# Attention and a mixture of experts on one core: expert tiles of two sizes, a third weight buffer, and a wait for added rows moved

## The chip, the cores and the metric

The kernel runs on one core of a Trainium2 chip. The metric is the device time of that core in microseconds; lower is better. Before the change the median of three runs is 2133.08 us (2132.16 to 2133.35).

## The reference

32 batches of 256 tokens of 256 channels pass a gated cross attention and then a mixture of 8 experts. Only the second half is touched by the change:

```python
x = hidden_states.reshape(-1, H)                 # 8192 rows of 256
cap = int(1.25 * ((T * K + E - 1) // E))         # 2560
probs = softmax(x @ router_gate)
topw, topi = top_k(probs, 2)                     # two experts a row
topw = topw / (topw.sum(-1, keepdims=True) + 1e-09)
gates = zeros((T, E)).at[arange(T)[:, None], topi].set(topw)
top_g, tok_idx = top_k(gates.T, cap)             # at most cap rows an expert
xe = x[tok_idx]
h = silu(xe @ gate_w) * (xe @ up_w)              # 256 -> 1024, per expert
ye = (h @ down_w) * top_g[..., None]             # 1024 -> 256
out = zeros_like(x).at[tok_idx].add(ye)
```

The result is `x + tanh(g_ffn) * out`. 8192 rows with two experts each are 16384 chosen rows.

## The kernel before

Five engines run programs of their own that wait for one another by semaphores: TensorE (`pe`), VectorE (`dve`), ScalarE (`act`), GpSimd (`pool`, it issues the indirect DMAs) and SyncE (`sp`, it issues all others in order, so a wait of one load holds back all that stand behind it).

The first stage, to about 910 us, is attention, batch by batch. On the way each row is normalised, gets its two experts and gates, and GpSimd scatters it with its row number, both gates and its first expert into the DRAM tensor `slots`, which has a region for each expert. `wsplit` in DRAM holds each expert's weights as float16 pairs (a high and a low part), 3 MB an expert.

The second stage, `tiles`, works through `NT` = 71 tiles of `TS` = 256 rows: each expert's rows are padded to whole tiles, and 64 + 7 is the most that can come out. Three tables in `tabs`, made by VectorE from the counts, say for each tile its expert, its first row in `slots`, and whether its weight buffer must be loaded (the DMA has this as a condition; a skipped load still signals). Tiles alternate between two buffers of everything: weights `wb`, rows `xe`, turned rows `eTh`/`eTl`, output `y`.

A tile on TensorE is 8 chunks of 128 of the 1024 hidden columns. `gate_up(t, c)` makes 12 matmuls (gate and up, three products of high and low parts, two halves of the 256 channels) into a `pair` bank; `down(t, c)` makes 6 (two halves of the rows, three products) into `ctx_ps` or `o_ps`, two chunks later; in chunk 4 `turn_tile` transposes the next tile's rows into `misc`. For each chunk ScalarE does silu (`sg`) and the high part (`hh`), VectorE the product (`h`, L1518) and the low part (`hl`, L1436). Once a tile ScalarE and VectorE make `eTh` and `eTl` (L1431) of the next; VectorE scales the result of the last tile into `y` (L1441, chunk 2) and computes the gates of its rows in eight small steps in chunks 3 to 6 (`gates`, L1485 to L1504). GpSimd then adds the rows of `y` to `out` with two indirect DMAs of 128 rows each (L769). Since a row may stand in two tiles, the adds of a tile start only when those before have landed (`s_add`).

The limits that cut an expert to `cap` rows come from a search of 30 + 14 steps (`search`), one step for each of the first 48 chunks, through VectorE and a small matmul of TensorE. Until it is done no gate is known, so the first `HOLD` = 6 tiles are kept unscaled in `held`; `held_gates` and `scale_held` finish them in tile 6, and GpSimd adds them (L776). `s_add` is also waited for in step 0 of `gates`, as `toki` and `y` of two tiles before must be added by then:

```python
if step == 0:
    if not (isinstance(t.n, int) and t.n < HOLD + 2):
        dve.wait_ge(s_add, 32 * (t.n - 1))
```

All engines run tiles 0 to 6 as straight code and the rest in a loop with a body of two tiles, where `t.n` is a register value.

Of the kernel before, what the change touches and what calls it, by code (L numbers as in the profile page):

```python
# [5 lines left out]
ALU = mybir.AluOpType  # L6
# [11 lines left out]
NT = T * K // TS + E - 1  # L18
HOLD = 6
# [45 lines left out]
class At:  # L65


    def __init__(self, n, half, par):
        self.n, self.half, self.par = n, half, par

    def shift(self, k):
        return At(self.n + k, self.half + (self.par + k) // 2, (self.par + k) % 2)
# [8 lines left out]
def at(n):  # L81
    return At(n, n // 2, n % 2)
# [78 lines left out]
def flamingo_block(nc, x, ctx_kT, ctx, g_xattn, g_ffn, wqkvT, wprojT, b_proj, router_w, gate_w, up_w, down_w, out):  # L161
# [7 lines left out]
    with ctx_stack:  # L169
# [72 lines left out]
        nti = sb("nti", [128, 8], I32)  # L242
        ntf = sb("ntf", [128, 8])
        tend = sb("tend", [128, 8])
        tnum = sb("tnum", [128, NT + 1])
        tcmp = sb("tcmp", [128, NT + 1, 8])
        tcmp2 = sb("tcmp2", [128, NT + 1, 8])
        texp = sb("texp", [128, NT + 1])
        tbase = sb("tbase", [128, NT + 1])
        tscr = sb("tscr", [128, NT + 1])  # L250
        tabs = sb("tabs", [128, 3, NT + 1], I32)
        thr_t = sb("thr_t", [128, NT + 1])
        cut_t = sb("cut_t", [128, NT + 1])
# [36 lines left out]
        wst = sb("wst", [128, 2, 3, 512])  # L290
        wout = sb("wout", [128, 2, 6, 512], F16)
# [4 lines left out]
        with ExitStack() as att_stack:  # L296
            def att(name, shape, dt=F32):
                return att_stack.enter_context(nc.sbuf_tensor(name, shape, dt))

            qst = att("qst", [128, 2, 4, 2, N], F16)  # L300
            kst = att("kst", [128, 2, 4, 2, KP], F16)
            p = att("p", [128, 8, 3, N])

        wb1 = sb("wb1", [128, 4, WPIECE], F16)
        wb = (wb0, wb1)
# [12 lines left out]
        toki = sb("toki", [128, 2, 2], I32)  # L318
# [52 lines left out]
        s_wl = [sem("expert_w0"), sem("expert_w1")]  # L371
# [61 lines left out]
        def tiles(eng, body, chain=None):  # L433
# [10 lines left out]
            with eng.Fori(HOLD // 2, (NT - 1) // 2) as i:  # L444
                for j in (1, 2):
                    if chain:
                        chain.n = 0
                        chain.base = start + (i - HOLD // 2) * (2 * chain.per) + (j - 1) * chain.per
                    body(At(2 * i + j, i + j // 2, j % 2))
                    if chain:  # L450
                        assert chain.n == chain.per, (chain.n, chain.per)
            if chain:
                chain.base, chain.n = start + (NT - 1 - HOLD) * chain.per, 0
            part(at(NT))
# [4 lines left out]
        def _(sp):  # L459
# [146 lines left out]
            def load_expert(t):  # L606
# [4 lines left out]
                wait(sp, y_filled, t.n - 1)  # L611
                sp.dma_start(wb[t.par][:], wsplit[bass.ds(e * 4, 4)].rearrange("q p c -> p q c"),
                             cond=new).then_inc(s_wl[t.par], 16)

            def load_rows(t):
# [3 lines left out]
                sp.dma_start(xe[:, t.par], slots[bass.ds(r0, TS)].rearrange("(s p) c -> p s c", p=128)).then_inc(s_xe[t.par], 16)  # L619

            def load_tile(t):
                load_rows(t)
                load_expert(t)
# [7 lines left out]
            load_tile(at(1))  # L631
            load_tile(at(2))
            with sp.Fori(1, (NT - 1) // 2) as i:
                for j in (1, 2):
                    load_tile(At(2 * i + j, i + j // 2, j % 2))
            load_tile(at(NT))
            sp.wait_ge(s_wl[1], 16 * ((NT + 1) // 2))
            sp.wait_ge(s_wl[0], 16 * ((NT + 1) // 2))
            sp.wait_ge(s_add, 32 * NT)

        @block.gpsimd
        def _(pool):
# [17 lines left out]
            chain(pool.iota(iscr[:, 16:16 + NT + 1], [[1, NT + 1]], base=0, channel_multiplier=0))  # L660
# [103 lines left out]
            def add_tile(t):  # L764
                pool.wait_ge(y_out, t.n + 1)
                wait(pool, s_add, 32 * t.n)
                settle(pool, pool_waits_over)
                for s in (0, 1):
                    pool.indirect_dma_start(out=out[:], out_offset=bass.IndirectOffsetOnAxis(ap=toki[:, t.par, s:s + 1], axis=0),  # L769
                                            in_=y[:, t.par, s], in_offset=None, compute_op=ALU.add).then_inc(s_add, 16)  # L770

            for n in range(HOLD):
                pool.wait_ge(held_scaled, n + 1)
                wait(pool, s_add, 32 * n)
                for s in (0, 1):
# [3 lines left out]
            with pool.Fori(HOLD // 2, (NT - 1) // 2) as i:  # L779
                for j in (1, 2):  # L780
                    add_tile(At(2 * i + j, i + j // 2, j % 2))

        @block.scalar
        def _(act):
# [72 lines left out]
            def high(t, c):  # L857
                u = t.n * 8 + c
# [3 lines left out]
            def tile(t):  # L862
# [4 lines left out]
                for c in range(8):  # L867
                    if not last:
                        u = t.n * 8 + c
# [3 lines left out]
                    if c == 0 and not (isinstance(t.n, int) and t.n == 0):  # L873
                        high(t.prev(), 7)
                    if c and not last:
                        high(t, c - 1)
                    if c == 4 and not last:
# [5 lines left out]
        def _(pe):  # L883
# [10 lines left out]
            def turn(src, width=128):  # L894

                for k in (0, 1):
                    for t in (0, 1):
# [170 lines left out]
            def turn_tile(t):  # L1068
                pe.wait_ge(s_xe[t.par], 16 * (t.half + 1))
                wait(pe, et_lo, t.n)  # L1070
                turn(lambda s, c: xe[:, t.par, s, c * 128:c * 128 + 128]).then_inc(et_filled, 1)

            def weights(t, part, low, c, k=0):

                off = (low * 3 + part) * 512
                if part < 2:
                    off += k * 256 + (c % 2) * 128
                    return wb[t.par][:, c // 2, off:off + 128]
                off += (c % 2) * 256
                return wb[t.par][:, c // 2, off:off + 256]  # L1080

            def gate_up(t, c):
                u = t.n * 8 + c
# [9 lines left out]
            def down(t, c):  # L1093
                u = t.n * 8 + c
# [4 lines left out]
                for s in (0, 1):  # L1099
                    rows = slice(s * 128, s * 128 + 128)  # L1100
# [479 lines left out]
```

## Time and profile before

| | |
|---|---|
| median of three runs | 2133.08 us |
| the profiled execution | 2136.88 us |
| its span | 2135.1 us |
| TensorE busy | 2006.7 us, 94% |
| VectorE busy | 1437.2 us, 67% |
| ScalarE busy | 1053.1 us, 49% |
| GpSimd busy | 845.3 us, 40% |

The page also cuts the span into 40 slices of 53.4 us; each digit is the busy share in tenths, PEclk TensorE's granted clock in tenths of full speed:

```profile
PE   4999999999999999769959999999999999999998
DVE  6688888888888887368835555555555555555554
PEclk9999999999999998579979999999999999999999
```

Slices 1 to 17 are attention, then come the tables and the search, and from slice 21 on the expert tiles alone. Profile names: PE is TensorE, PEld its weight loads, DVE VectorE, ACT ScalarE, POOL GpSimd, SPq the DMAs that SyncE issues. Matmuls overlap, so the time of one in a timeline (0.27 us) is not what it costs; the distance of starts is.

### The profile page before, as it was taken

To read this page: it belongs to the slowest core of one execution; us is meant where nothing else is said; L and a number is where in the kernel's file an instruction comes from. 1 tells how busy PE (TensorE), PEld (TensorE's weight loads), DVE (VectorE), ACT (ScalarE), POOL (GpSimd) and SP (SyncE) were. 2 spreads that over 40 slices of the span, in tenths; PEclk is the share of its full clock that TensorE was granted. 3 is DMA by queue.
4 is the path that set the end of the run, shared out by engine and by line. 5 is a ranking of instruction groups with operands and counts; after the bars stand their busy time and mean duration, and the time that the engine had idled before them with its cause. 6 is when DMAs were issued, how large, how long until landed. Compare 5 with 4: busy or idle time off the path is not lost. (4 is left out here: it accounts for less than half of the span.)

```text
span 2135.1 us, 60091 instructions
## 1 busy us (share of the span) xinstructions
PE 2006.7 (94%) x19025; PEld 1515.4 (71%) x19025; DVE 1437.2 (67%) x4535; ACT 1053.1 (49%) x2812; POOL 845.3 (40%) x995
## 2 busy tenths in 40 slices
PE   4999999999999999769959999999999999999998
PEld 2455555555555555357858888888888888888887
DVE  6688888888888887368835555555555555555554
ACT  1777777777777776323323333333333333333333
POOL 3567777777777775410131121121121112112112
PEclk9999999999999998579979999999999999999999
DMA  3556666656666566130143152422412413314212
GB/s 111 151 182 192 192 196 188 191 187 191 195 197 187 185 191 207 70 135 12 26 94 94 30 152 35 148 32 35 149 31 34 153 30 90 98 30 150 37 30 30
DMA packets 217698, 248.98 MB, mean 117 GB/s; under 512 B 58914, under 2 KB 200996, under 8 KB 217636
## 3 DMA queue, kind: packets, MB, share of 16 engines
q1 hardware_dynamic: 191044, 212.54, 31.6%
q0 software_dynamic: 26592, 35.67, 9.6%
q8 instruction: 33, 0.54, 0.1%
q14 instruction: 29, 0.24, 0.0%
HBM read 326.22 MB, written 101.22 MB: 200 GB/s over the span
## 5 line engine op out<-in xcount | busy, mean ns | idle before, releaser
L885 PE MATMUL pair<-eTh,wb 128*128 128x256 f16 x4544 | 684.4, 273 | 2.1 <-DVE eTl L1431 1.5
L872 ACT ACTIVATE sg<-pair 128x256 f32<-128x256 f32 x568 | 217.6, 383 | 714.8 <-PE pair L885 714.8
L1518 DVE TENSOR_TENSOR h<-sg,pair 128x256 f32<-128x256 f32 x568 | 239.3, 421 | 464.1 <-ACT sg L872 463.1
L769 POOL DMA_INDIRECT out<-y,toki x130 | 202.3, 1556 | 836.8 <-DVE y L1441 785.1
L885 PEld LDWEIGHTS pair<-eTh,wb 128*128 128x128 f16 x4544 | 445.8, 99 | 53.7 <-DVE eTl L1431 1.9
L1216 DVE TENSOR_REDUCE negall<-pair 128x2 f32<-128x666 f32 x512 | 425.8, 833 | 61.5 <-PE pair L885 52.4
L885 PE MATMUL pair<-eTl,wb 128*128 128x256 f16 x2272 | 434.9, 273 | 0.0
L801 ACT ACTIVATE p<-self_ps 128x512 f32<-128x512 f32 x512 | 305.1, 596 | 212.5 <-PE self_ps L885 208.4
L885 PE MATMUL o_ps<-wb,hh 128*128 128x256 f16 x1120 | 229.7, 273 | 22.6 <-DVE hl L1436 22.6
L885 PE MATMUL pair<-kst,qst 48*128 48x333 f16 x1024 | 237.8, 315 | 6.0 <-DMA kst<-k_turn 4.8
L885 PEld LDWEIGHTS pair<-eTl,wb 128*128 128x128 f16 x2272 | 222.8, 98 | 26.3
L1436 DVE TENSOR_TENSOR hl<-h,hh 128x256 f16<-128x256 f32 x568 | 236.8, 417 | 0.1
L885 PE MATMUL ctx_ps<-wb,hh 128*128 128x256 f16 x1152 | 235.5, 272 | 1.3 <-ACT hh L860 0.7
L860 ACT CAST hh<-h 128x256 f16<-128x256 f32 x568 | 225.2, 396 | 0.2 <-DVE h L1518 0.2
L885 PE MATMUL self_ps<-qst,kst 49*128 49x256 f16 x1024 | 203.7, 280 | 4.6 <-ACT p L801 4.1
L885 PE MATMUL o_ps<-p,va 128*32 128x256 f32 (+1 forms) x3072 | 200.7, 396 | 0.0
L806 ACT ACTIVATE p<-ctx_ps 77x256 f32<-77x256 f32 x512 | 189.1, 369 | 0.0
L885 PE MATMUL ctx_ps<-wb,hl 128*128 128x256 f16 x576 | 156.9, 272 | 0.0
L885 PE MATMUL o_ps<-wb,hl 128*128 128x256 f16 x560 | 152.9, 273 | 0.0
L674 POOL DMA_INDIRECT slots<-row,idx x128 | 133.0, 1039 | 45.9 <-ACT wst L849 22.7
L885 PE MATMUL ctx_ps<-qst,kst 49*77 49x256 f16 x512 | 146.6, 286 | 0.6
L885 PEld LDWEIGHTS o_ps<-wb,hh 128*128 128x128 f16 x1120 | 109.5, 98 | 39.2 <-issue 23.5
(249 smaller groups left out, 2984.6 us busy)
## 6 DMA issues: line engine op xcount, KB each, us to landing
wb<-wsplit SPq DMA_DIRECT2D x73, 3072.0 KB, 11.6
wsplit<-wout SPq DMA_DIRECT2D x32, 768.0 KB, 3.4
xe<-slots SPq DMA_DIRECT2D x72, 260.0 KB, 2.7
kst<-k_turn SPq DMA_DIRECT2D x128, 126.0 KB, 2.5
qst<-q_turn SPq DMA_DIRECT2D x128, 96.0 KB, 2.2
k_turn<-ks SPq DMA_DIRECT2D x32, 336.0 KB, 2.9
xb<-x SPq DMA_DIRECT2D x32, 256.0 KB
q_turn<-qs SPq DMA_DIRECT2D x32, 256.0 KB, 2.2
```

The lines of the kernel that those rows point to most:

```text
L674: pool.indirect_dma_start(out=slots[:], out_offset=bass.IndirectOffsetOnAxis(ap=idx[:, b.par, c, t:t + 1], axis=0), in_=row[:, b.par, t], ...
L769: pool.indirect_dma_start(out=out[:], out_offset=bass.IndirectOffsetOnAxis(ap=toki[:, t.par, s:s + 1], axis=0), in_=y[:, t.par, s], in_off ...
L801: act.activation(p[:, s % 8, 0:2].rearrange("p k q -> p (k q)"), self_ps[:], ACT.Exp).then_inc(self_exp, 1)
L806: last = act.activation(p[0:NC, bh[1] % 8, 2], ctx_ps[0:NC, 0:N], ACT.Exp)
L860: act.copy(hh[:, c % 4], h32[:, c % 2]).then_inc(hhi_done, 1)
L872: act.activation(sg[:, c % 2], bank[c % 4 // 2][:, c % 2, 0:TS], ACT.Silu, scale=1.0 / WS).then_inc(silu_done, 1)
L885: return pe.matmul(out_, l, r, start=start, stop=stop, **kw)
L1216: last = dve.tensor_reduce(negall[:, at_:at_ + 2], bank[half][:, :, 0:NK], AX, ALU.max, negate=True)
L1436: dve.tensor_tensor(hl[:, c % 4], h32[:, c % 2], hh[:, c % 4], ALU.subtract).then_inc(hlo_done, 1)
L1518: dve.tensor_tensor(h32[:, c % 2], sg[:, c % 2], bank[c % 4 // 2][:, c % 2, TS:2 * TS], ALU.mult).then_inc(mult_done, 1)
```

## The change

- Tiles come in groups of five, k = 0 to 4: four of 256 rows and one of 128 (`short`). There are 15 groups, so 75 tiles with 17280 rows in all, against 71 tiles with 18176. An expert's rows are cut into blocks of 128; pairs of blocks go to the long tiles (at most 60), what is left to the short ones. The tables are computed for both kinds.
- A short tile has 4 chunks. A chunk holds two pieces of 128 hidden columns side by side for the 128 rows, so ScalarE's and VectorE's operations keep their shape of 128 x 256; TensorE's gate and up matmuls have 128 columns instead of 256 and there are 24 in a chunk; down has 6 of 256 columns.
- Long tiles use `wb0` and `wb1`, short ones the new `wb2`. The memory for it comes from `wst` and `wout`, which now lie in the space that attention gives back.
- SP asks for the weights of k = 0 before its rows, for all others after them. A load waits until the last tile that used its buffer is done (`reused`).
- The wait for `s_add` is taken out of `gates` and put in front of `y` (`y_evac`); `toki` gets five buffers. The gates of a short tile stand in its chunks 0 to 3, `turn_tile` and `eTl` in its chunk 2.
- `HOLD` is 7; the held tiles' gates are computed in chunk 5 of tile 6, and `scale_held` follows from chunk 6 on. The search keeps 48 chunks.
- The loop has a body of ten tiles and 6 rounds (tiles 8 to 67); the tiles before and behind are straight code. The dummy rows and weights of a tile behind the last are no longer loaded.

The diff, cut to its core:

```diff
+NHALF = T * K // HS + E - 1
+FIVES = NHALF // 9
+NT, NFULL, NTAB = 5 * FIVES, 4 * FIVES, 5 * FIVES + 5
+HOLD = 7
+LOOP0, ROUNDS, SEARCH = HOLD + 1, 6, 48
...
+    def chunks(self):
+        return 4 if self.short else 8
...
+    def added(self):
+        return 144 * self.fifth + 32 * self.k
...
+    def reused(self):
+        return self.n - (4 if self.short else 1 if self.k >= 2 else 2)
...
-            with eng.Fori(HOLD // 2, (NT - 1) // 2) as i:
-                for j in (1, 2):
+            with eng.Fori(0, ROUNDS) as i:
+                for j in range(10):
...
-                wait(sp, y_filled, t.n - 1)
-                sp.dma_start(wb[t.par][:], wsplit[bass.ds(e * 4, 4)].rearrange("q p c -> p q c"),
-                             cond=new).then_inc(s_wl[t.par], 16)
+                wait(sp, y_filled, t.reused)
+                sp.dma_start(wb[t.buffer][:], wsplit[bass.ds(e * 4, 4)].rearrange("q p c -> p q c"),
+                             cond=new).then_inc(s_wl[t.buffer], 16)
...
             def load_tile(t):
-                load_rows(t)
-                load_expert(t)
+                if t.k == 0:
+                    load_expert(t)
+                    load_rows(t)
+                else:
+                    load_rows(t)
+                    load_expert(t)
...
+            def pieces(t, c):
+                return [(c, 0, TS)] if not t.short else [(2 * c, 0, HS), (2 * c + 1, HS, HS)]
...
             def gate_up(t, c):
-                u = t.n * 8 + c
+                u = t.chunk0 + c
                 wait(pe, mult_done, u - 3)
                 for part in (0, 1):
-                    last = three(bank[c % 4 // 2][:, c % 2, part * TS:part * TS + TS],
-                                 lambda k: weights(t, part, 0, c, k), lambda k: weights(t, part, 1, c, k),
-                                 lambda k: eTh[:, t.par, k, :], lambda k: eTl[:, t.par, k, :])
+                    for piece, first, cols in pieces(t, c):
+                        last = three(bank[c % 4 // 2][:, c % 2, part * TS + first:part * TS + first + cols],
+                                     lambda k: weights(t, part, 0, piece, k), lambda k: weights(t, part, 1, piece, k),
+                                     lambda k: eTh[:, t.par, k, 0:cols], lambda k: eTl[:, t.par, k, 0:cols])
...
             def y_evac(t):
                 dve.wait_ge(y_filled, t.n + 1)
-                for s in (0, 1):
+                if not (isinstance(t.n, int) and t.n < HOLD + 2):
+                    dve.wait_ge(s_add, t.prev().added)
+                for s in range(t.blocks):
...
                 if step == 0:
-                    if not (isinstance(t.n, int) and t.n < HOLD + 2):
-                        dve.wait_ge(s_add, 32 * (t.n - 1))
...
-                    if isinstance(t.n, int) and t.n == HOLD:
-                        if c == 0:
-                            held_gates()
-                        elif c <= HOLD:
-                            scale_held(c - 1)
+                    if isinstance(t.n, int) and (t.n, c) == (HOLD - 1, 5):
+                        held_gates()
+                    for n in range(HOLD):
+                        if isinstance(t.n, int) and (t.n, c) == (HOLD - 1 + (n + 6) // 8, (n + 6) % 8):
+                            scale_held(n)
```

## Rows read from the trace of the kernel before

**Rows 1.** Who TensorE waited for: total us, times, longest.

```profile
PE o_ps L885 <- DVE hl L1436: 22.6, 3, 22.2
...
PE misc L898 <- DMA xe<-slots: 13.9, 1, 13.9
...
PE pair L885 <- DMA wb<-wsplit: 0.6, 1, 0.6
```

**Rows 2.** A stretch: length, busy us of engines (instructions), PEclk, DMA share, GB/s.

```profile
1200.00:1400.00 200.00, 200.00 (x1833) 178.80 (x1832) 110.80 (x392) 74.07 (x211) 37.27 (x24) 1.00 0.36 96
```

**Rows 3.** Timeline of TensorE in one tile: start, us, operation.

```profile
1503.28 0.60 PE L898 MATMUL misc<-ident,xe 128*128 128x128 f32 x4
1503.72 0.60 PE L885 MATMUL pair<-eTh,wb 128*128 128x256 f16 x4
...
1505.03 0.27 PE L885 MATMUL ctx_ps<-wb,hh 128*128 128x256 f16 x1
...
1505.68 0.60 PE L885 MATMUL pair<-eTh,wb 128*128 128x256 f16 x4
```

**Rows 4.** Groups of instructions, weight loads: busy us, mean ns, idle before.

```profile
L885 PEld LDWEIGHTS pair<-eTh,wb 128*128 128x128 f16 x4544 | 445.8, 99 | 53.7 <-DVE eTl L1431 1.9 <-DVE h L1518 0.9
```

**Rows 5.** Timeline of TensorE in attention, the count of chosen rows.

```profile
410.69 0.17 PE L885 MATMUL pair<-seen,ones 128*128 128x8 f16 x1
410.71 0.17 PE L885 MATMUL pair<-sel,tri 128*128 128x8 f16 x1
410.74 0.17 PE L885 MATMUL pair<-seen,ones 128*128 128x8 f16 x1
```

**Rows 6.** Timeline of VectorE in the same tile as group 3.

```profile
1499.64 0.42 DVE L1436 TENSOR_TENSOR hl<-h,hh 128x256 f16<-128x256 f32 x1
1499.98 0.87 DVE L1441 TENSOR_SCALAR y<-o_ps,gf 128x256 f32<-128x256 f32 x2
...
1503.23 0.42 DVE L1518 TENSOR_TENSOR h<-sg,pair 128x256 f32<-128x256 f32 x1 [0.61 <-ACT sg L872]
...
1503.72 0.41 DVE L1436 TENSOR_TENSOR hl<-h,hh 128x256 f16<-128x256 f32 x1
...
1504.53 0.69 DVE L1431 TENSOR_TENSOR eTl<-misc,eTh 128x512 f16<-128x512 f32 x1
```

**Rows 7.** Timelines of TensorE, GpSimd and VectorE around the held adds.

```profile
1048.79 0.60 PE L885 MATMUL pair<-eTh,wb 128*128 128x256 f16 x4
...
1054.44 1.61 POOL L776 DMA_INDIRECT out<-held,toki_h  x1 [138.19 <-DVE held L1472]
...
1061.04 1.56 POOL L776 DMA_INDIRECT out<-held,toki_h  x1 [3.10 <-DMA out<-held,toki_h]
...
1094.63 0.23 DVE L1485 TENSOR_SCALAR ga<-xe,texp 128x2 f32<-128x2 f32 x1 [22.27 <-DMA out<-held,toki_h]
```

**Rows 8.** Adds, issue to landing: 1110 to 1122 (a load runs), 1144 to 1160.

```profile
DMA to landing us min/median/max: 7.2/7.4/7.6
...
DMA to landing us min/median/max: 3.7/3.7/3.7
```

**Rows 9.** The chain that ended last: start, us, what.

```profile
1109.04 12.41 DMA wb<-wsplit
```

**Rows 10.** DMA queues from 1140 us to the end; issues of rows with landing.

```profile
q1 hardware_dynamic: 22656, 53.73, 16.2%
q0 software_dynamic: 17856, 16.26, 13.8%
...
xe<-slots SPq DMA_DIRECT2D x60, 260.0 KB, 2.7
```

**Rows 11.** Timeline of TensorE, transposes of two tiles during the search.

```profile
1019.10 0.63 PE L898 MATMUL misc<-ident,xe 128*128 128x128 f32 x4
...
1038.83 0.63 PE L898 MATMUL misc<-ident,xe 128*128 128x128 f32 x4
```

**Rows 12.** Timeline, the last add of the kernel.

```profile
2129.94 1.55 POOL L769 DMA_INDIRECT out<-y,toki  x1 [0.30 <-issue]
```

More of the change, by code:

```diff
@@ L452, in tiles @@
             if chain:
-                chain.base, chain.n = start + (NT - 1 - HOLD) * chain.per, 0
-            part(at(NT))
+                chain.base, chain.n = start + 10 * ROUNDS * chain.per, 0
+            for n in range(LOOP0 + 10 * ROUNDS, NT + 1):
+                part(at(n))
         block = ctx_stack.enter_context(nc.Block())
@@ L630, in _ @@
             load_rows(at(0))
[L631 to L639, printed above, removed]
+            for n in range(1, LOOP0):
+                load_tile(at(n))
+            with sp.Fori(0, ROUNDS) as i:
+                for j in range(10):
+                    load_tile(tile_in_loop(i, j))
+            for n in range(LOOP0 + 10 * ROUNDS, NT):
+                load_tile(at(n))
+            for n in (NT - 3, NT - 2, NT - 1):
+                sp.wait_ge(s_wl[at(n).buffer], 16 * at(n).loads)
+            sp.wait_ge(s_add, at(NT).added)
         @block.gpsimd
@@ L773, in _ @@
                 pool.wait_ge(held_scaled, n + 1)
-                wait(pool, s_add, 32 * n)
-                for s in (0, 1):
+                wait(pool, s_add, at(n).added)
+                for s in range(at(n).blocks):
                     pool.indirect_dma_start(out=out[:], out_offset=bass.IndirectOffsetOnAxis(ap=toki_h[:, n, s:s + 1], axis=0),
@@ L866, in tile @@
                     return turned_high(t.next())
-                for c in range(8):
+                for c in range(t.chunks):
                     if not last:
-                        u = t.n * 8 + c
+                        u = t.chunk0 + c
                         act.wait_ge(gu_filled, u + 1)
@@ L892, in three, with turn @@
                 return last
-            def turn(src, width=128):
+            def turn(src, blocks=2):
                 for k in (0, 1):
-                    for t in (0, 1):
+                    for t in range(blocks):
                         last = pe.transpose(misc[:, k * 256 + t * 128:k * 256 + t * 128 + 128],
@@ L1116, in tile @@
                     return turn_tile(t.next())
-                for c in range(8):
+                for c in range(t.chunks):
                     if not last:
@@ L1120, in tile @@
                             pe.wait_ge(et_lo, t.n + 1)
-                            pe.wait_ge(s_wl[t.par], 16 * (t.half + 1))
+                            pe.wait_ge(s_wl[t.buffer], 16 * t.loads)
                             if zero:
@@ L1470, in scale_held @@
             def scale_held(n):
-                for s in (0, 1):
+                for s in range(at(n).blocks):
                     last = dve.tensor_scalar(held[:, n, s], held[:, n, s], gf_h[:, n, s:s + 1], None, ALU.mult)
@@ L1512, in tile @@
                 early = isinstance(t.n, int) and t.n < HOLD
-                for c in range(8):
+                gates_at = 0 if t.short else 3
+                for c in range(t.chunks):
+                    u = t.chunk0 + c
                     if not last:
-                        u = t.n * 8 + c
                         dve.wait_ge(silu_done, u + 1)
@@ L1520, in tile @@
                         search(u, 0)
-                    elif 3 <= c < 7 and not last:
-                        gates(t, 2 * c - 6)
+                    elif gates_at <= c < gates_at + 4 and not last:
+                        gates(t, 2 * (c - gates_at))
                     if c == 0 and not zero:
-                        low_h(t.prev(), 7)
+                        low_h(t.prev(), t.prev().chunks - 1)
                     if c and not last:
@@ L1536, in tile @@
                         dve.tensor_copy(tails[:, t.n], xe[:, t.par, :, C:ROW]).then_inc(gf_ready, 1)
-                    elif 3 <= c < 7 and not early and not last:
-                        gates(t, 2 * c - 5)
+                    elif gates_at <= c < gates_at + 4 and not early and not last:
+                        gates(t, 2 * (c - gates_at) + 1)
                     if early:
                         search(u, 2)
-                    if c == 4 and not last:
+                    if c == t.chunks // 2 and not (isinstance(t.n, int) and t.n >= NT - 1):
                         turned_low(t.next())
```

198 lines of the change are left out of this document (130 added, 68 removed).

## The prediction

> **What bounds the kernel now.** I read first what TensorE waited for [rows 1], then a stretch in the middle of the expert stage [rows 2], then single instructions. The reader is to see that TensorE has no idle time there: 200.00 us busy in 200 us, 1833 matmuls, so 0.1091 us for each. All other engines wait for it. Besides fewer columns only its two idle stretches could give anything: 13.9 us ahead of the first tile, until its rows are loaded, and 22.2 us early in the stage where it waits for hl of VectorE.
>
> One tile of 256 rows is 8 chunks of 18 matmuls (12 gate and up, 6 down) and four transposes. From the starts in [rows 3], 1503.28 to 1503.72 is 0.44 us for the transposes, 1503.72 to 1505.68 is 1.96 us for a chunk. A tile is 144 x 0.1091 + 0.44 = 16.15 us; 71 tiles and one more set of transposes are 1147.1 us.
>
> **Part 1: fewer columns.** After it there are 60 tiles of 256 rows (60 x 16.15 = 969.0 us) and 15 of 128. A short tile has 96 gate and up matmuls of 128 columns, 24 down matmuls of 256 columns (24 x 0.1091 = 2.62 us) and two transposes (0.22 us). Open is p, the price of a 128-column float16 matmul with its own weight load; no row has one. From below: half of 0.1091, 0.0546 us. From above: a load of 128x128 float16 weights is recorded at 99 ns [rows 4]; if loads did not overlap one another, p would be 0.099. The nearest rows are those of the count of chosen rows: matmuls of 8 columns, each with another 128x128 float16 weight, start at 410.69, 410.71 and 410.74 [rows 5], 25 ns apart. So a load takes its turn every 25 ns and the rest of its 99 ns is latency. I take p = 0.056: the columns' share of 0.1091 halved, what is over 256 columns at the granted 2.4 GHz (2.4 ns) kept. A short tile is 5.38 + 2.62 + 0.22 = 8.22 us, 15 are 123.3. Sum 1092.3 against 1147.1: **-54.8 us**.
>
> The Trainium skill (TensorE: Matmul & The Clock Gate, "LDWEIGHTS (loading the stationary operand)") gives a load as its columns over 1.2 GHz, 107 ns for 128; by that alone the 96 matmuls would gain almost nothing and the sum would turn positive. The same page ("Weight-path perf modes") names a faster load for full 128-column weights that are not float32; the 25 ns of the trace agree with this one.
>
> **Part 2: VectorE in a short tile.** It does the ends of a tile in half the time. Chunk 2 now has both y of the tile before and eTl of the next. By starts [rows 6]: hl 0.34, h the same, y 0.87, small gate steps 0.15, eTl 0.69, in all 2.4 us, as long as TensorE's chunk with its transposes. Until now eTl began 1.30 us behind h of its chunk (1504.53 - 1503.23) and ended at 1.99; TensorE needs it a chunk behind the transposes, at 2.5. In a short tile it ends at 2.4. The cover is just used up: 0 to 0.5 us a tile, 0 to 8 in all; I take 0.1 each, **+1.5**.
>
> **Part 3: the wait for added rows.** Today the gates of tile 7 wait until all held tiles are added: VectorE sits 22.27 us until 1094.63 [rows 7]. The adds are a chain on GpSimd; it begins at 1054.44, a tile takes 6.6 us (1061.04; two adds of 1.6 us and a landing; 6.4 later on), six take 40.2. The change takes the wait from the gates and puts it, for one tile's adds fewer, in front of y: y of tile 7, in chunk 2 of tile 8, waits for tiles 0 to 5. Count from the first held add, T. It comes 5.65 us behind the start of the chunk that scales (1048.79 now, chunk 6 of tile 6 after it), and two chunks with some 1.1 us of waits (5.0 us) lead from there to tile 7, so tile 7 starts at T - 0.7. y stands 2.6 us behind the start of its chunk 2 (1499.98 against 1503.72 - 0.44 - 3 x 1.96), so VectorE comes to it at T - 0.7 + 16.15 + 3.9 + 2.6 = T + 22. The chain would be ready at 4 x 6.4 + 4.6 (tile 4 has one add) + 5.7 = T + 35.9. But weights are now loaded beside it: the third buffer's for tile 9 from T + 14.5, behind tile 7's gates, and tile 10's from T + 19.6, each keeping the DMA engines busy some 11 us. Beside a load an add lands in 7.4 us instead of 3.7 [rows 8]. Three cycles become 2 to 3 us longer: ready at T + 43.5 (bounds 35.9 and 48). Queued behind the wait on VectorE are y, h, the gates of tile 8 and hl of chunk 2. TensorE needs that hl 2.6 us after VectorE stops; from the end of the wait to TensorE's restart it was 1.03 us (gates and hl), now y (0.87) and h (0.34) come before. It stands 43.5 + 2.2 - 24.6 = 21.1 us instead of 22.2: **-1.1** (bounds -9 and +4). The stall moves rather than goes.
>
> **Part 4: weight loads.** A load has taken 12.41 us [rows 9], and TensorE then waited 0.6 us [rows 1]. Of a group of five tiles (k = 0 to 4, 4 the short one), loads for k = 2 and 3 keep this window of one tile. Those of k = 0 are asked for a long and a short tile ahead, those of k = 1, behind the short tile's gates, a long tile ahead. The routing that the reference's inputs give (2057, 2044, 1734, 2096, 2332, 2092, 1983, 2046 rows) puts the changes of expert at full tiles 8, 16, 23, 31, 40, 48 and 56, mostly k = 0. The third buffer adds 5 loads, asked for over a tile ahead. On SP's queue the rows of k = 0 now lie behind its weights, and are asked for at chunk 6 of k = 3, some 7 us ahead of use; they land in 2.7 us [rows 10] and the weights are in by then. **0** (0 to +2).
>
> **Part 5: the ends.** The search keeps its 48 chunks but meets a seventh tile's eTl and hold. A tile takes 19.7 us there (1019.10 to 1038.83, [rows 11]), 3.6 over the steady one, of which I put 1.1 to the tile and the rest to its chunks: **+1.1**. The tables get some 14 small operations more on VectorE, about 1.7 us; the idle stretch ahead of tile 0 is ended by its rows' DMA [rows 1], behind SP's pad rows, so I take 0 (to +1.7). The last tile has one add: the second has started 1.85 us behind the first [rows 12], and its half of y is 0.4 us: **-2.2**.
>
> **Part 6: the loop is five times longer.** From 1140 us to the end no instruction queue moved a packet, only the two data queues did [rows 10]: a body of two tiles (592 matmuls and loads) stays on the chip. The new body has 2 x (8 x 148 + 2 x 122) = 2856, VectorE's some 320 operations beside waits. If it can't stay, each of the 5 jumps back must fetch. From below 0. From above a whole landing of 3.7 us [rows 8] with nothing hidden: 19. TensorE has 1.5 us of work ahead at the jump, since hl is ready 0.9 us early (1504.13 against 1505.03, [rows 3, 6]) and a down step (0.65) is issued then; against a landing of 2.7 us that leaves 1.2. I take 1.0 each, **+5**.
>
> The Trainium skill (Runtime: NRT & Kernel Launch, "Instruction fetch mechanics") says that instruction memory is refilled in blocks of 16 KiB and that a taken branch whose target isn't held forces a fetch before anything runs. It speaks against this change; the trace shows only that the short loop fetches nothing.
>
> **Sum.** -54.8 + 1.5 - 1.1 + 0 + 1.1 - 2.2 + 5 = -50.5 us. The profiled execution has 2136.88 us (span 2135.1), 3.8 above the median of 2133.08; -50.5 from its own time is 2086.4, from the median **2082.6 us**, which I give.
>
> **Rivals.**
> A, the forecast: 2082.6, chance 0.52.
> B, the jumps cost nothing and the held adds are ready at T + 36 (5 and 8 us less): 2070. For it: TensorE has work queued at steady state. Against: the loads beside the adds. Chance 0.22.
> C, the jumps cost whole landings (19 instead of 5) and the adds take until T + 48: 2101. Chance 0.18.
> D, slower: p is bound by the weight load. It decides from p = 0.091, where 1440 x (p - 0.056) eats the 50.5 us; at 0.099 it is +62, so 2144. Against it stand [rows 5]. Chance 0.06.
> E, the change doesn't do what it says: with buffers and rows late, TensorE waits 3 us in each group and the saved columns are lost (15 x 3 = 45), near 2128. Chance 0.02.
>
> The range takes A with its bounds, B and most of C: 2066 to 2101. About 0.2% (4.3 us) is what a measurement of this kernel can tell from no change. Faster 0.93, same 0.01, slower 0.06.
>
> **What would show it.** In the changed profile: starts of 128-column matmuls 0.056 us apart, a short tile of 8.2 us (part 1); little or no idle of TensorE behind eTl in short tiles (part 2); one long wait of TensorE in tile 8, near 21 us, ended by adds of held rows (part 3); packets of the instruction queues all through the loop and a gap each ten tiles (part 6); one add at the end. The prediction is wrong if a short tile is well over 8.2 us, if gaps come in every group of five, or if the wait in tile 8 is gone.

## The result, and the profile after

The changed kernel takes 2106.39 us (median of four runs, 2105.75 to 2109.88) against 2132.62 us for the kernel before on the same chip: a ratio of 0.987, interval 0.9853 to 0.9886, some 26 us faster. The forecast was 2082.6 us, with 2066 to 2101 as its range: the direction is right, the gain is half of what was forecast, and the time lies outside the range. The profiled execution took 2105.75 us, its span 2104.0 us, 31.1 less than the span of before; before's profiled execution was some 4 us above its own median.

The page of the changed kernel (busy time by engine, TensorE's granted clock in 40 slices, two queues):

```profile
PE 1952.9 (93%) x19223; PEld 1474.3 (70%) x19223; DVE 1407.9 (67%) x4535; ACT 1035.9 (49%) x2759; POOL 834.8 (40%) x989
...
PEclk8899999999999999669989999999999999999999
...
q8 instruction: 117, 1.92, 0.4%
q14 instruction: 75, 0.61, 0.1%
```

TensorE's busy time fell by 53.8 us, as forecast for the columns; the span fell by only 31.1. So TensorE stands idle more than before. Who it waited for, from 915 us to the end (answers to [rows 1]):

```profile
PE ctx_ps L954 <- DVE hl L1543: 21.1, 2, 20.8
PE pair L954 <- issue: 15.4, 5, 3.5
PE misc L967 <- DMA xe<-slots: 14.7, 1, 14.7
```

The first and the third line are old acquaintances (22.6 and 13.9 in [rows 1]). The second is new: five waits, one for each jump back of the loop, that end with nothing the profile shows ("issue"). Two of the five in TensorE's timeline; the number in brackets is the idle time ahead:

```profile
1245.90 0.61 PE L954 MATMUL pair<-eTh,wb 128*128 128x256 f16 x4 [2.97 <-issue]
...
1394.71 1.02 PE L954 MATMUL pair<-eTh,wb 128*128 128x256 f16 x4 [2.63 <-issue]
```

At the second, the matmuls behind the gap take 1.02 us instead of 0.61. The same place cut into stretches of 2 us; the numbers are the busy time of TensorE, its weight loads, VectorE, ScalarE and GpSimd, with counts, then the granted clock, the DMA share and GB/s. The last line is the first stretch behind the other gap:

```profile
1390.00:1392.00 2.00, 2.00 (x20) 1.61 (x17) 1.00 (x5) 0.71 (x3) 0.00 (x0) 1.00 0.68 109
1392.00:1394.00 2.00, 0.09 (x1) 0.00 (x0) 0.64 (x2) 0.14 (x1) 0.00 (x0) 1.00 0.30 75
1394.00:1396.00 2.00, 1.29 (x7) 0.90 (x8) 0.00 (x0) 0.00 (x0) 0.00 (x0) 0.69 0.03 8
1396.00:1398.00 2.00, 2.00 (x11) 1.40 (x10) 0.00 (x0) 0.45 (x2) 0.00 (x0) 0.50 0.01 4
...
1246.00:1248.00 2.00, 2.00 (x20) 1.78 (x20) 0.00 (x0) 0.50 (x2) 0.00 (x0) 1.00 0.99 409
```

After 2.63 us of idleness the granted clock is 0.50, the lower level of 1.2 GHz, for some 3 us: 11 matmuls in 2 us instead of 20. Behind the gap of 2.97 us it stays at 1.00. So a jump can cost more than its gap. The starts of the transposes give the whole price; here those around the second gap, 20.63 us apart:

```profile
1385.59 0.60 PE L967 MATMUL misc<-ident,xe 128*128 128x128 f32 x4
...
1406.22 0.38 PE L967 MATMUL misc<-ident,xe 128*128 128x128 f32 x2
```

Between such starts, a steady long tile is 16.17 us, the five tiles with a jump are 19.31, 20.63, 20.68, 19.61 and 22.75 us, in all 22.1 us more. The gaps themselves are 15.4 of this, the lower clock behind three of them nearly all of the rest. And from 1400 to 2000 us the instruction queues are at work, which in [rows 10] don't appear at all:

```profile
q8 instruction: 51, 0.84, 0.6%
q14 instruction: 27, 0.22, 0.1%
```

### The profile page after: what moved, and what is told of

Read it like the earlier page. It is cut to its first block, busy times and chain, and to the rows that moved or that the text cites. A ratio compares the mean times of both kernels' runs of the same rounds, so it can differ in the third digit from the quotient of the medians.

```text
span 2104.0 us, 59636 instructions
## 1 busy us (share of the span) xinstructions
PE 1952.9 (93%) x19223; PEld 1474.3 (70%) x19223; DVE 1407.9 (67%) x4535; ACT 1035.9 (49%) x2759; POOL 834.8 (40%) x989
## 4 chain that ended last, share of the span: by engine, by line
PE 79%; issue 6%; DVE 5%; ACT 5%; DMA 3%; POOL 1%; SPq 1%; ACTq 0%; DVEq 0%; POOLq 0%
PE pair L954 39%; PE o_ps L954 17%; PE ctx_ps L954 9%; PE misc L954 7%; PE self_ps L954 3%; PE misc L967 3%; DMA out<-held,toki_h 1%; ACT p L870 1%; DVE negall L1300 1%; PE ctx_ps L1017 1%; DVE xr L1384 1%; ACT p L875 1%; ACT oT L860 1%; PE pair L982 1%; DVE gall L1352 1%
## 5 line engine op out<-in xcount | busy, mean ns | idle before, releaser
L954 PE MATMUL pair<-eTh,wb 128*128 128x256 f16 (+1 forms) x4800 | 665.3, 263 | 16.8 <-issue 15.4
L941 ACT ACTIVATE sg<-pair 128x256 f32<-128x256 f32 x540 | 206.9, 383 | 699.3 <-PE pair L954 699.3
L1626 DVE TENSOR_TENSOR h<-sg,pair 128x256 f32<-128x256 f32 x540 | 227.4, 421 | 450.5 <-ACT sg L941 448.6
L836 POOL DMA_INDIRECT out<-y,toki x122 | 190.4, 1560 | 804.0 <-DVE y L1550 715.4
L954 PE MATMUL pair<-eTl,wb 128*128 128x256 f16 (+1 forms) x2400 | 435.3, 263 | 0.0
L954 PE MATMUL ctx_ps<-wb,hh 128*128 128x256 f16 x1088 | 222.9, 273 | 22.6 <-DVE hl L1543 21.1
L1543 DVE TENSOR_TENSOR hl<-h,hh 128x256 f16<-128x256 f32 x540 | 225.5, 418 | 0.0
L929 ACT CAST hh<-h 128x256 f16<-128x256 f32 x540 | 214.2, 397 | 19.7 <-DVE h L1626 19.7
L954 PE MATMUL o_ps<-wb,hh 128*128 128x256 f16 x1072 | 220.5, 274 | 0.0
L954 PEld LDWEIGHTS o_ps<-p,va 128*32 128x32 f32 (+1 forms) x3072 | 88.6, 112 | 65.4 <-issue 11.8
```

The costliest lines, as they stand in the source:

```text
L929: act.copy(hh[:, c % 4], h32[:, c % 2]).then_inc(hhi_done, 1)
L941: act.activation(sg[:, c % 2], bank[c % 4 // 2][:, c % 2, 0:TS], ACT.Silu, scale=1.0 / WS).then_inc(silu_done, 1)
L954: return pe.matmul(out_, l, r, start=start, stop=stop, **kw)
L1543: dve.tensor_tensor(hl[:, c % 4], h32[:, c % 2], hh[:, c % 4], ALU.subtract).then_inc(hlo_done, 1)
L1626: dve.tensor_tensor(h32[:, c % 2], sg[:, c % 2], bank[c % 4 // 2][:, c % 2, TS:2 * TS], ALU.mult).then_inc(mult_done, 1)
```

## The experiments

Each kernel was compared with the kernel before on the same chip. Experiments 1 to 4 were run together, so were 5 to 8 and 9 to 11. The changed kernel itself was not run beside them: the kernel before took 2132.6 us beside it and 2135.5, 2134.0 and 2134.5 beside the three groups, so a difference to its 2106.4 is uncertain by 2 to 3 us. The theory at the start: the missing 20 us are TensorE's own instruction fetch at the jumps, and the stall of 21 us is the held rows' adds. The rivals: the gaps come from the other engines' jumps or from some other part of the change, or the length of the body is harmless.

**1. Whose jump is it.** TensorE's instructions written out straight, all other engines keep their loop.

```diff
-            tiles(pe, tile)
+            tiles(pe, tile, straight=True)   # for n in range(LOOP0, NT + 1): part(at(n))
```

> The changed kernel with one difference: TensorE's tiles 8 to 67 are straight code and not a loop of ten tiles; the other engines keep their loops. Theory F (at each jump back TensorE has to fetch its own code, since ten tiles of it do not stay on the chip): the five gaps, 22 us by the distances of the transposes around them, vanish: 2084 (2081 to 2088). Rival G (the gaps come from another engine's jump, on which TensorE waits, or from the register arithmetic of the jump itself on all engines): the gaps of 3 us stay, 2100 to 2106.

Measured: 2086.63 us (2082.53 to 2088.13), ratio 0.977 (0.9749 to 0.9786). TensorE's waits:

```profile
PE ctx_ps L958 <- DVE hl L1547: 20.8, 2, 20.6
...
PE o_ps L958 <- ACT hh L933: 5.6, 5, 1.3
```

The issue gaps are gone, all five. In their place TensorE waits some 1.1 us for ScalarE at each of the other engines' jumps. By the starts of the transposes the five tiles are 5.7 us over the steady one instead of 22.1: 16.4 us of the gain are TensorE's own jumps. Another 2.3 of the 19.0 us between the two spans are an earlier start of tile 0 (925.42 against 927.68), ahead of the code that differs. Straight code is fetched as well (63 packets on queue q8 from 1200 to 2000 us, against 69 in the changed kernel), and no gap comes of it: what costs time is the jump, not the volume.

**2. More buffers for y.** `y` gets five buffers instead of two, `toki` ten, and y of a tile waits for the adds of three tiles fewer than now (y of tile 7 for those of tiles 0 to 2). The loop stays.

```diff
-                    dve.wait_ge(s_add, t.prev().added)
+                    dve.wait_ge(s_add, t.shift(-4).added)
-                    last = dve.tensor_scalar(y[:, t.par, s], ...
+                    last = dve.tensor_scalar(y[:, t.k, s], ...
```

> The changed kernel with five buffers for y and ten for toki, so that y of a tile waits for the adds of five tiles before and not of two; the wait itself stays. Theory S (the 20.8 us of tile 8 are only the wait for a free y buffer behind the chain of held adds): y of tile 7 needs tiles 0 to 2, ready 20 us behind the first held add, and VectorE comes at 22; no wait is left there nor at tiles 8 to 11. With the slow clock behind the stall 22 to 23 us less: 2084. Rival M (the wait moves on to the next tiles, since the chain of adds takes 43 us and later adds queue behind it): 8 to 15 us of it come back, 2092 to 2100.

Measured: 2081.20 us (2080.61 to 2084.45), ratio 0.975 (0.9734 to 0.9767). The long wait for hl is down to one of 0.2 us, the gaps at the jumps stay:

```profile
PE ctx_ps L955 <- DVE hl L1544: 0.2, 1, 0.2
...
PE pair L955 <- issue: 14.7, 5, 3.2
```

The stall of 21 us is the wait for the adds and nothing else, and with room for y nothing came in its place: the three tiles from it on take 22.7 us less by their transposes. That the medians are 25.2 apart is in part an earlier tile 0 (923.14 against 927.68).

**3. Rows first for every tile.** SP's order of before (rows, then weights) for k = 0 too.

```diff
-                if t.k == 0:
-                    load_expert(t)
-                    load_rows(t)
-                else:
-                    load_rows(t)
-                    load_expert(t)
+                load_rows(t)
+                load_expert(t)
```

> The changed kernel with the weights of k = 0 asked for behind its rows, as for all other tiles. They are then asked for in chunk 6 of k = 3, 0.9 + 8.2 = 9.1 us ahead of use, where the trace of before has loads of 8.5 to 12.4 us. Theory: the six changes of expert at k = 0 cost 0 to 3.3 us each, 6 to 15 us in all, so 2112 to 2121: the order is worth something. Rival: loads land in time, within 3 us of 2106.

Measured: 2140.77 us (2132.14 to 2144.72), ratio 1.002 (1.0005 to 1.0035): slower than the kernel before, and 34 us behind the changed one, far more than the 6 to 15 us that I had expected. TensorE's waits:

```profile
PE pair L950 <- DMA wb<-wsplit: 21.1, 6, 4.1
PE pair L950 <- issue: 19.0, 6, 3.6
```

One of them in TensorE's timeline, and the request of the weights it waits for in SyncE's:

```profile
1277.21 0.61 PE L950 MATMUL pair<-eTh,wb 128*128 128x256 f16 x4 [4.08 <-DMA wb<-wsplit]
...
1265.12 0.38 SPq L671 DMA_DIRECT2D wb<-wsplit  x1
```

The weights are asked for 12.1 us ahead of the restart, about the 12.41 us of a load [rows 9], but the short tile in front gives them only some 8. The waits stand 150 to 157 us apart, in tiles 10, 20 to 70; the seventh, at 2050.57 us, is the sixth of the "issue" line. I had expected six changes of expert at 0 to 3.3 us each. By the routing in the prediction five of the seven fall on k = 0 and two on k = 3. But long tiles take two buffers in turn, so a change in k = 3 needs a second load, for the other buffer, in the k = 0 behind it. So all seven changes load weights there. Each makes its tile 3.2 to 6.3 us longer, again more than the 3.1 to 4.1 us of the gap, since the clock drops behind five of them; the seven sum to 34.5 us, 4.9 each. The two swapped requests are thus worth more than half of the columns' gain.

**4. Two tiles more in straight code.** `LOOP0` becomes 10, so that tiles 7 and 8 have plain numbers and the condition `t.n < HOLD + 2` drops the wait for their y, whose buffers nobody has used yet.

```diff
-LOOP0, ROUNDS, SEARCH = HOLD + 1, 6, 48
+LOOP0, ROUNDS, SEARCH = HOLD + 3, 6, 48
```

> The changed kernel with tiles 8 and 9 taken out of the loop into the straight code. There the tile number is a plain number, so the waits in front of y of tiles 7 and 8 (whose buffers have never been used) fall away; the first wait is that of y of tile 9 in tile 10, which needs the adds of tiles 0 to 7. Theory S: VectorE comes there at T + 46 (T the first held add), the adds are ready at T + 56: a wait of TensorE of some 10 us instead of 20.8, total 2095 (2090 to 2099). Rival: other waits in tile 8 end the same time (rows, weights), the total stays at 2104 to 2107.

Measured: 2098.05 us (2094.93 to 2103.74), ratio 0.983 (0.9801 to 0.9851). The wait moved to y of tile 9, which needs the adds of tile 7 too, and is 16.5 us on TensorE. VectorE:

```profile
1123.15 0.48 DVE L1551 TENSOR_SCALAR y<-o_ps,gf 128x256 f32<-128x256 f32 x1 [17.45 <-DMA out<-y,toki]
```

The first held add began at 1059.01 us, so this is T + 64.1; seven undisturbed cycles of 6.4 us and one of 4.6 would be done at T + 49.4. VectorE comes there at T + 46.7, 24.5 us later than in the changed kernel, but two more tiles' adds stand in front of it, and weight loads run beside them. Postponing the meeting point buys less than it seems while the chain is behind.

**5, 6. The length of the body alone.** The kernel before, with ten and with four tiles in its body instead of two.

```diff
-            with eng.Fori(HOLD // 2, (NT - 1) // 2) as i:
-                for j in (1, 2):
+            with eng.Fori(0, 6) as i:          # body of four: Fori(0, 16), range(1, 5)
+                for j in range(1, 11):
...
-                    body(At(2 * i + j, i + j // 2, j % 2))
+                    body(At(10 * i + HOLD + j, 5 * i + (HOLD + j) // 2, j % 2))
```

> The kernel before with one thing changed: its loop over tiles holds ten tiles instead of two (six rounds, five jumps back, the four tiles left over straight behind it), on all engines that share that loop. Tiles, columns, buffers and waits are those of before. If the gaps at the jumps in the changed kernel come from the length of the body alone, the same five gaps appear here: 22.1 us more (the sum of the five tiles' excess in the changed kernel), a ratio to before of 1.010 (1.008 to 1.012), 2.6 to 3.5 us of idle TensorE each 161 us (ten tiles) and instruction packets through the whole loop. Rival: the gaps belong to something else in the change (the register arithmetic for tiles in groups of five, the third buffer's loads). Then the ratio is 1.000 (0.999 to 1.002).

> The kernel before with four tiles in the body (16 rounds, 15 jumps back), some 1184 matmuls and weight loads on TensorE a round, against 592 in the body of two and 2960 in the body of ten. Either this body still stays on the chip, then the time is that of before (ratio 0.998 to 1.002), no gap at a jump and no instruction packets in the middle of the loop; or it is fetched anew each round, and 15 jumps at 4.4 us (22.1 by 5) are 66 us, a ratio of 1.031. I expect the first.

Measured, ten tiles: 2163.30 us (2160.52 to 2165.03), ratio 1.014 (1.0122 to 1.0157), 29 us more than before. Four tiles: 2133.74 us, ratio 0.9999 (0.999 to 1.0009). The waits of the first:

```profile
PE pair L886 <- issue: 14.3, 5, 3.1
```

Its instruction queues over the whole span (with the body of four it is 36 and 31 packets, and none from 1200 to 2000 us):

```profile
q8 instruction: 118, 1.93, 0.4%
q14 instruction: 67, 0.55, 0.1%
```

The body's length alone makes the five gaps; the five tiles with a jump take 20.63 to 21.09 us instead of 16.17, 23.5 us in all. Another 3.8 us lie scattered over some other tiles, of which the waits for weights (2.2 us) are a part; I had not expected those, and the ratio is above the expected 1.012.

**7. Both repairs.** Experiments 1 and 2 together.

> The changed kernel with both repairs: TensorE's part of the loop written out straight, and five buffers for y with the wait for added rows four tiles later. The first alone took 19.8 us off the changed kernel's 2106.4, the second 25.2. If the two are independent they add up: 2061.4 (2057 to 2066), a ratio to before of 0.966. Rival: they overlap, because without the stall TensorE meets GpSimd's and ScalarE's own jumps and loads with less slack, or because the adds are still late at the later point: then 2068 to 2080, with a wait of TensorE for hl or for hh left in the list of waits.

Measured: 2065.76 us (2064.52 to 2067.74), ratio 0.968 (0.9668 to 0.97); the two gains add up but for 4 us, and tile 0's earlier starts in experiments 1 and 2 (2.3 and 4.5 us), which the sum of the two gains holds, are enough for that. The longest of TensorE's waits that are left:

```profile
PE misc L972 <- DMA xe<-slots: 14.3, 1, 14.3
PE o_ps L959 <- ACT hh L934: 4.9, 5, 1.2
```

**8. The wait back in the gates.**

```diff
             def y_evac(t):
-                if not (isinstance(t.n, int) and t.n < HOLD + 2):
-                    dve.wait_ge(s_add, t.prev().added)
...
                 if step == 0:
+                    if not (isinstance(t.n, int) and t.n < HOLD + 2):
+                        dve.wait_ge(s_add, t.prev().added)
```

> The changed kernel with the wait for added rows back in front of the gates, as before the change, and nothing else. VectorE comes to the gates of tile 7 some 4.3 us earlier than to its y (the first held add plus 17.9 in the kernel before, plus 22.2 in the changed one). If the adds are ready at the same moment (T + 43.6), VectorE and TensorE stand 4.3 us longer: 2110.7. If the loads of weights beside the adds now start later too, since they wait for these gates, the adds are ready up to 3.4 us earlier and it is 1 us: 2107.4. So I expect 2109 (2107 to 2113): the move of the wait is worth 1 to 5 us of the change. Rival: the move alone has hidden the stall of before and the loads made a new one; then the wait is far longer than 25 us here, 2120 or more.

Measured: 2121.03 us (2110.67 to 2123.79), ratio 0.993 (0.9908 to 0.9951). TensorE's waits:

```profile
PE ctx_ps L954 <- DVE hl L1543: 34.2, 7, 26.9
```

VectorE's timeline, the long wait and one late in the stage:

```profile
1108.85 0.23 DVE L1592 TENSOR_SCALAR ga<-xe,texp 128x2 f32<-128x2 f32 x1 [26.94 <-DMA out<-held,toki_h]
...
2043.57 0.23 DVE L1592 TENSOR_SCALAR ga<-xe,texp 128x2 f32<-128x2 f32 x1 [2.58 <-DMA out<-y,toki]
```

My expectation had the wrong tile. In the changed kernel the first gates inside the loop are those of tile 8; they come only one chunk behind y of tile 7 but wait for one tile of adds more. The wait is 26.94 instead of 21.40 us, and the gates of later tiles wait again, in six shorter waits of VectorE of 0.5 to 2.6 us, 8.3 in all; ahead of each the DMA engines had been busy for some 7 us with a weight load (share 0.94 to 1.04). So the move of the wait is worth some 13 us (34.2 against 21.1 us of waits, 14.6 us between the medians) in this kernel: 6 in the long wait, 7 in the short ones. My line "-1.1" compared with the kernel before, so it showed neither what the change adds to the wait nor what the move takes off it.

**9. All engines straight, five y.**

> The changed kernel with five buffers for y and the loop written out straight on all five engines, not on TensorE alone. With TensorE alone straight the five tiles in which the other engines jump back still take 17.1 to 17.5 us instead of 16.17 (starts of the transposes: 1.33, 1.01, 1.19, 0.97 and 1.20 more, 5.7 us in all), with a wait of TensorE for hh of ScalarE of 1.0 to 1.2 us in each. If these are ScalarE's (and VectorE's) own jumps, they go: 2065.8 - 5.7 = 2060.1 (2058 to 2063), a ratio to before of 0.9655. Rival: each engine's straight code is fetched too, five engines' streams through one queue, and VectorE or ScalarE runs dry now and then: 2064 or more.

Measured: 2058.80 us (2056.2 to 2060.69), ratio 0.965 (0.9619 to 0.9689): the fastest of all, 47.6 us under the changed kernel. The waits of 1.2 us at the jumps are gone, and what TensorE still waits for, besides the first tile's rows and eTl, is VectorE in the search, and ScalarE once behind the search and once at the very end:

```profile
PE self_ps L957 <- DVE gcmp L1484: 4.4, 12, 0.6
PE ctx_ps L957 <- ACT hh L932: 1.6, 2, 0.8
```

**10, 11. Where the body stops being held.** Six and eight tiles in the body of the kernel before.

> The kernel before with six tiles in the body (10 rounds, 9 jumps back, four tiles straight behind it): 1776 matmuls and weight loads of TensorE a round. A body of four tiles (1184) showed no gap and 0.9999, one of ten (2960) five tiles of 20.6 to 21.1 us instead of 16.17 and 27.3 us in all. If six are held: a ratio of 1.000 and no instruction packets in the loop. If they are fetched: 9 times 4.7 us, 42 us, a ratio of 1.020. I expect that they are held (60 to 40).

> The same with eight tiles in the body (8 rounds, 7 jumps back): 2368 matmuls and weight loads a round. If they are fetched: 7 times 4.7 us, 33 us, a ratio of 1.015, and tiles of 20.8 us every 133 us. If they are held: 1.000. I expect that they are fetched.

Measured: six tiles 2173.35 us, ratio 1.020 (1.0158 to 1.0239); eight tiles 2171.78 us, ratio 1.018 (1.0137 to 1.0213). The waits with six tiles:

```profile
PE pair L886 <- issue: 27.3, 9, 3.4
```

And with eight:

```profile
PE pair L885 <- issue: 24.8, 7, 4.5
```

I had put 60 to 40 on six being held, and it is not: nine gaps, one for each jump. The edge lies between 1184 and 1776 matmuls and weight loads a round. By distance the jumps of six tiles cost 39.7 us (4.4 each), of eight 37.0 (5.3), of ten 23.5 (4.7). So the price goes roughly by the number of jumps: beyond the edge ten tiles (five jumps) are cheaper than six or eight, which lie too near each other to be told apart (2171.35 to 2180.30 and 2166.07 to 2174.96 us).

The Trainium skill (Runtime: NRT & Kernel Launch, "Instruction fetch mechanics") gives TensorE room for 2048 instructions. The edge found here, between 1184 and 1776 with waits and register instructions on top, is near that figure. It also says that a taken branch forces a fetch when its target isn't in the current window of two pages of 256 instructions. For TensorE the runs show otherwise: bodies of 592 and 1184 jump back without a gap or an instruction packet. Experiment 1 agrees with its statement that the next page is fetched while the current one runs. It gives no price for the jump; that is the 4.4 to 5.3 us above.

| kernel | median us | ratio to before |
|---|---|---|
| changed | 2106.39 | 0.987 |
| 1 TensorE straight | 2086.63 | 0.977 |
| 2 five y | 2081.20 | 0.975 |
| 3 rows first | 2140.77 | 1.002 |
| 4 two tiles peeled | 2098.05 | 0.983 |
| 5, 11, 10, 6: body of 10, 8, 6, 4 | 2163.30, 2171.78, 2173.35, 2133.74 | 1.014, 1.018, 1.020, 1.000 |
| 7 straight TensorE and five y | 2065.76 | 0.968 |
| 8 wait in the gates | 2121.03 | 0.993 |
| 9 all straight and five y | 2058.80 | 0.965 |

## Why the prediction was half right

**Part 1, the columns, right.** The starts of matmuls with 128 columns:

```profile
1185.78 0.39 PE L954 MATMUL pair<-eTh,wb 128*128 128x128 f16 x4
1186.01 0.28 PE L954 MATMUL pair<-eTl,wb 128*128 128x128 f16 x2
1186.12 0.39 PE L954 MATMUL pair<-eTh,wb 128*128 128x128 f16 x4
```

Six matmuls take 1186.12 - 1185.78 = 0.34 us, 0.056 each: the p that I had taken. A group of five is 12.10 + 12.33 + 3 x 16.17 = 72.94 us between transposes; less four long tiles that leaves 8.26 for the short one, against 8.22 plus 0.1. That a weight load takes its turn in 25 ns [rows 5] was the right row to go by, and rival D fell with it.

**Part 2, VectorE in the short tile, smaller.** At most 0.04 us a tile instead of 0.1, 0.6 instead of 1.5; from 915 us on the list of waits has TensorE waiting for eTl once, 1.5 us in the first tile, as before.

**Part 3, the wait for added rows, right.** GpSimd's first held add, two later ones, VectorE's y and TensorE behind it:

```profile
1058.19 1.61 POOL L843 DMA_INDIRECT out<-held,toki_h  x1 [140.76 <-DVE held L1581]
...
1077.66 1.55 POOL L843 DMA_INDIRECT out<-held,toki_h  x1 [3.06 <-DMA out<-held,toki_h]
...
1089.49 1.55 POOL L843 DMA_INDIRECT out<-held,toki_h  x1 [8.42 <-DMA out<-held,toki_h]
...
1101.83 0.87 DVE L1550 TENSOR_SCALAR y<-o_ps,gf 128x256 f32<-128x256 f32 x2 [21.40 <-DMA out<-held,toki_h]
...
1103.97 0.37 PE L954 MATMUL ctx_ps<-wb,hh 128*128 128x256 f16 x1 [20.82 <-DVE hl L1543]
```

Ready at T + 43.6 (forecast 43.5), VectorE there at T + 22.2 (22), the wait on TensorE 21.1 in all (21.1). That the ready time is met to 0.1 us is in part luck. I had three cycles longer by 2 to 3 us each; in the trace two are: the one from 1077.66 on, beside two weight loads in a row, took 11.8 us instead of 6.5, and the single add of tile 4 behind it 6.8 instead of 4.6. The sum is the same. What the argument missed is that the wait need not be there at all: tile 7's y and tile 8's y go to buffers that nobody has used, and only because the tile's number is a register in the loop does the condition that would spare them not apply (experiment 4, where the wait then comes at tile 9), and five buffers take the stall away whole (experiment 2).

**Part 4, weights and rows, right.** No wait of TensorE for weights is left, where there was one of 0.6 us. The price of the other order is experiment 3. Tiles of k = 1 take 16.31 us instead of 16.17 in every second group, 0.9 us in all, and a few others are 0.1 over; I haven't followed that up.

**Part 5, the ends, wrong by some 3 us.** From TensorE's first transposes to the last ones ahead of the long stall (of the ninth tile in the new kernel, of the eighth in the old one), the new kernel is 18.4 us over its steady pace and the old one 19.3: -0.9 instead of +1.1. The tail gained nothing, though:

```profile
2092.39 1.81 POOL L836 DMA_INDIRECT out<-y,toki  x1 [12.74 <-DVE y L1550]
2094.51 1.55 POOL L836 DMA_INDIRECT out<-y,toki  x1 [0.30 <-issue]
2098.98 1.55 POOL L836 DMA_INDIRECT out<-y,toki  x1 [2.92 <-DMA out<-y,toki]
```

The last tile does have one add only, but it is short, so the adds of the tile before it are issued just 6.6 us earlier and have to land first. From the start of TensorE's last matmul (2094.12) to the end it is 9.9 us; before it was 9.1 (2126.02 to 2135.1). I took the step at the add that falls away and not at the wait that then ends last: +0.8 instead of -2.2. Tile 0 starts 2.4 us later (927.68 against 925.27); 0.9 of it is the longer wait for the first rows (14.72 against 13.86), for which I had 0 to 1.7 and took 0, the rest already lies in attention. The start moves from run to run: it is 921.9 to 925.4 us in the five traces that keep the tiles of before, 923.1 to 928.3 in the eight of the changed kernel and its variants, on the mean 2.2 later.

**Part 6, the jumps, the step that failed.** Forecast 1.0 us a jump, 5 in all; measured 22.1 in all. The mechanism was named right (experiments 1, 5 and 6), the size was not: the +5 of the sum should have been +22, and even the upper bound of 19 was too low. Two terms were wrong. First, I set 1.5 us of queued work against the fetch, and a landing of 2.7 us of a rows' DMA in place of its length; the gap alone is 2.6 to 3.5 us. Of a cover nothing is to be seen: at each of the five jumps a packet of 16 KB on queue q8 starts within 0.15 us of the moment at which TensorE runs out (at 1391.94, where the gap begins at 1392.08). The packet takes 0.9 to 1.5 us, and TensorE restarts 2.8 to 3.4 us behind its start; what the rest goes on, the trace doesn't show. Second, I had no term for what follows a gap: in two of the five the clock stays at the full level and the tile loses its gap and 0.2 us more (3.1 and 3.4 us), in three it is granted at half for a while and the tile loses 4.5, 4.5 and 6.6 us, 1.5 to 3.1 more than its gap. Had I taken the bound (19) I would have given 2096.6, and the measured 2106 would still lie 10 above.

**The sum.** Forecast -50.5, measured -31.1 between the two spans. The difference of 19.4: jumps +17.1, tail +3.0, start +2.4, k = 1 and the like +1.0, short tiles -0.9, the stretch of the stall -1.1 (-2.2 instead of -1.1), search -2.0; together +19.5. Between the medians the gain is 26.2, some 5 us smaller still: the profiled execution of before was a longer one by 4.3 us. Most of that seems to lie in its first 1130 us: in experiment 6, which does the same work, the tile that began at 1131.4 us began at 1128.2, with the start 1.9 us sooner and the long stall 1.0 shorter (21.2 us). So the differences above make the start and the stall of the changed kernel look some us better than against an ordinary execution of before. From the median the forecast is off by 24 us.

**The rivals.** C was the nearest (2101), in part by luck: its 19 us of jumps were whole landings, where the gaps are 15.4 us and the lower clock the rest of 22.1, and 4.5 of its us stood for adds at T + 48, which were ready at T + 43.6. B (2070) was refuted by experiment 5 and by the same adds, D by the starts of the matmuls, E by the list of waits.

## What to carry to other kernels

A loop's body has a length up to which it costs nothing and beyond which every jump costs TensorE some us, here 3 to 7; when a change lengthens the body, look in the trace for the instruction queues and price each jump at the 4 to 5 us that it was here on average, or write the loop out straight. When a gap is priced, add what the lower clock behind it takes: here a gap of 3.5 us cost 6.6. And a wait on adds or loads that are far behind is better met with more buffers than at another place: the move of the wait spared 13 us of new trouble but left the old stall of 21, which five buffers took away.

## What the runs showed of the hardware

- A jump back over a body of 1776 or more matmuls and loads on TensorE: 2.5 to 4.5 us idle, 4.4 to 5.3 us in all on the average of a run. With a body of 592 or 1184: no gap and no instruction packets.
- Straight code of 75 tiles is fetched all the time (63 packets of 16.4 KB in 800 us) and runs with one "issue" gap of 0.3 us (experiment 9).
- After 2.63 us of idleness behind steady work the granted clock was 0.50 for about 3 us, after 2.97 us at another jump it was not. The length of the gap doesn't decide it: it was 0.50 after 2.49 us too (experiment 4) and 1.00 after 3.27 us. What does isn't settled.
- A cycle of two indirect adds of 128 rows took 6.5 us, and 11.8 us while two loads of 3 MB each ran one behind the other.
